# One kernel, four transformer layers: the setup block is emptied and its loads and weight folding are placed inside later blocks

## What was changed

The setup block is left with no instruction of an engine. The first layer issues its own loads at once: `x` of batch 0, the context and the constants on SyncE, and the small weights and columns on ScalarE's queue. The large weights are loaded after the first batch's query stacks are on their way. The folding runs between the steps 9 to 15 of the first attention and behind them: 24 one-column products of TensorE, six scalings on ScalarE with their low parts on VectorE, and two products that spread a shift over all rows. The cast of `sel48` moves to the first experts block, and M moves to the attention block of the third layer. The exponential's table is loaded ahead of the second query instead of behind it, the memset of `v_narrow` comes behind the first norm, and the memset of `weights` is in three parts. The class `Lead` has a new argument `ahead`, 0 by default.

```diff
+            raw_b = sb("w_wide_raw", [P, E_AT - B_AT])
+            raw_a = core.x14[:, :, :].rearrange("p t d -> p (t d)")
+            raw_small = core.vb1[:, 0:A_AT]
+            rep = sb("a1_shift", [P, P])
+            rep64 = sb("a2_shift", [NC, P])
+            gained = (("a1q", "a1gx"), ("a1k", "a1gy"), ("a1li2", "a1g3"), ("a2q", "a2gx"), ("a2li2", "a2g3"), ("a1v", "a1gy"))
+            shifts = (("a1q", "a1bx", P), ("a1k", "a1by", P), ("a1li2", "a1b3", P), ("a2q", "a2bx", P), ("a2li2", "a2b3", P),
+                      ("a2k", "a2by", NC))
+
+            def given(name):
+                if name in W64:
+                    return core.X(name)
+                at, w = SPLIT[name]
+                return raw_a[:, at - A_AT:at - A_AT + w] if at < B_AT else raw_b[:, at - B_AT:at - B_AT + w]
+
+            small = slice(0, A_AT)
+            s_cst = b.sem("load_consts")
+            s_col = b.sem("load_cols")
+            s_w64 = b.sem("load_w_ctx")
+            s_small = b.sem("load_w_small")
+            s_row0 = b.sem("load_rows_first")
+            s_wfo = b.sem("load_w_out")
+            s_wa = b.sem("load_w_attn")
+            s_rest = b.sem("load_rest")
+            s_small_hi = b.sem("w_small_hi")
+            s_small_lo = b.sem("w_small_lo")
+            s_th = b.sem("tanh")
+            s_bo = b.sem("out_bias")
+            s_identb = b.sem("ident_bf")
+            s_rep = b.sem("shifts_spread")
+            s_folded = b.sem("shift_products")
+            s_wh = b.sem("w_attn_hi")
...
+                if load and u == 0:
+                    pe.wait_ge(s_wfo, 16)
...
+                pe.wait_ge(s_w64, 16)
...
+            if load:
+                pe.wait_ge(s_cst, 16)
             lead.tensor(pe, 0)
+            if load:
+                pe.wait_ge(s_small_lo, 1)
             query(0)
             lead.tensor(pe, 1)
 
+            def shift_products(part):
+                if part == 0:
+                    pe.wait_ge(s_wa, 48)
+                    fold[0] = b.R.fill(pe, "fold")
+                for w, shift, rows in shifts[2 * part:2 * part + 2]:
+                    for m in range(4):
+                        k = {"a1q": 0, "a1k": 4, "a1li2": 8, "a2q": 12, "a2li2": 16, "a2k": 20}[w] + m
+                        mm = pe.matmul(fold[0][:, k:k + 1], given(w)[:, m * P:m * P + P], core.Cc(shift, 0, rows),
+                                       start=True, stop=True)
+                mm.then_inc(b.R.full if part == 2 else s_folded, 1)
+
+            def shift_rows(name, spread):
+                pe.wait_ge(s_rep, 2)
+                bank = b.R.fill(pe, name)
+                pe.matmul(bank, spread[:, :], given(name), start=True, stop=True).then_inc(b.R.full, 1)
+
+            fold = [None]
+
             def side(pe, i):
                 u, m = att.steps[i]
+                if load and i in (11, 12, 13):
+                    shift_products(i - 11)
...
+                pe.wait_ge(s_identb, 1)
             att.tensor_begin(pe, lambda pe: query(1))
             att.tensor(pe, side)
+            if load:
+                shift_rows("a1v", rep)
+                shift_rows("a2v", rep64)
             out(PAIR - 1)
...
+            if load:
+                for dst, name, width, sem in ((core.w64, "w64", 256, s_w64), (core.col, "col", N_COL, s_col)):
+                    a.dma_start(dst[:, 0:width], io[name][:, 0:width]).then_inc(sem, 16)
+                a.dma_start(raw_small, io["wsplit"][:, small]).then_inc(s_small, 16)
+                for name in ("L0bv", "L0bo"):
+                    at = ROW[name][0]
+                    a.dma_start(core.R(name), io["row"][:, at:at + D]).then_inc(s_row0, 16)
+                a.wait_ge(s_small, 16)
+                a.activation(core.wsmall[1][:, small], raw_small, ACT.Copy).then_inc(s_small_hi, 1)
+                a.wait_ge(s_col, 16)
+                a.activation(core.tg[:, :], core.col[:, COL["gx"][0]:COL["gx"][0] + 8], ACT.Tanh).then_inc(s_th, 1)
             bank = b.R.read(a, "k")
             a.activation(t.kp[:, 0, :, :].rearrange("p u n -> p (u n)").bitcast(F32R), bank[:, 0:PAIR * NKE], ACT.Identity,
                          bias=core.Cc(L + "bk")).then_inc(s_khi, 1)
-            for u in range(2):
-                lead.scalar_hi(a, u)
-                query(u)
+            lead.scalar_hi(a, 0)
+            query(0)
+            lead.scalar_hi(a, 1)
+            a.preload_act_table_set("natural_log_exp_and_others")
+            query(1)
+
+            def gains(k):
+                name, gain = gained[k]
+                a.wait_ge(s_folded, min(k // 2 + 1, 2))
+                if k >= 4:
+                    b.R.read(a, "fold")
+                a.activation(core.W(name, 1), given(name), ACT.Copy, scale=core.Cc(gain)).then_inc(s_wh, 1)
+
+            def spread(out, rows, shift):
+                a.activation(out[:, :], core.K("ident", 0, P, rows), ACT.Identity, scale=0.0, bias=core.Cc(shift, 0, rows))\
+                    .then_inc(s_rep, 1)
+
+            def shift_rows(name, out):
+                bank = b.R.read(a, name)
+                a.activation(out[:, :], bank, ACT.Copy).then_inc(b.R.free, 1)
 
             def side(a, i):
                 u, m = att.steps[i]
+                if load and i == 9:
+                    spread(rep, P, "a1by")
+                    spread(rep64, NC, "a2by")
+                if load and i in (12, 13, 14):
+                    gains(2 * (i - 12))
+                    if i < 14:
+                        gains(2 * (i - 12) + 1)
...
+            if load:
+                shift_rows("a1v", core.vb1)
+                gains(5)
+                shift_rows("a2v", core.vb2)
+                both = core.w64[:, W64["a2k"][0]:W64["a2k"][0] + 1024]
+                a.activation(both, both, ACT.Copy, scale=core.Cc("a2gy", 0, NC))
 
...
             stats(0)
+            if load:
+                v.wait_ge(s_col, 16)
+                v.wait_ge(s_small_hi, 1)
+                v.tensor_tensor(core.wsmall[0][:, small], raw_small, f32(core.wsmall[1][:, small]),
+                                ALU.subtract).then_inc(s_small_lo, 1)
+                v.wait_ge(s_cst, 16)
+                v.tensor_copy(core.identb[:, :], core.K("ident")).then_inc(s_identb, 1)
+                v.wait_ge(s_th, 1)
+                v.wait_ge(s_row0, 32)
+                v.tensor_scalar(core.R("L0bo"), core.R("L0bo"), core.tg[:, 0:1], None, ALU.mult).then_inc(s_bo, 1)
             bank = b.R.read(v, "k")
...
             stats(1)
+            lead.vector_lo(v, 0)
             bank = b.D.read(v, "v")
...
+            def gains(k):
+                name, gain = gained[k]
+                v.wait_ge(s_wh, k + 1)
+                v.scalar_tensor_tensor(core.W(name, 0), given(name), core.Cc(gain), f32(core.W(name, 1)), ALU.mult,
+                                       ALU.subtract)
+
+            def shifts_in():
+                bank = b.R.read(v, "fold")
+                v.tensor_copy(core.bias[:, :], bank[:, 0:24]).then_inc(b.R.free, 1)
+                b.R.done(v, "fold")
+                for k, name in ((8, "a1li2b"), (16, "a2li2b")):
+                    at, w = COL[name]
+                    v.tensor_tensor(core.bias[:, k:k + 4], core.bias[:, k:k + 4], core.col[:, at:at + w], ALU.add)
+
             def side(v, i):
                 u, m = att.steps[i]
+                if load and i == 13:
+                    shifts_in()
+                if load and i == 12:
+                    v.wait_ge(s_rest, 16 * 3)
+                    for name, k in (("L3bo", 3), ("L3fb", 7)):
+                        v.tensor_scalar(core.R(name), core.R(name), core.tg[:, k:k + 1], None, ALU.mult)
+                if load and i in (13, 14, 15):
+                    gains(2 * (i - 13))
+                    if i < 15:
+                        gains(2 * (i - 13) + 1)
...
             g.memset(f32(t.kc[:, :, :, :]), 1.0).then_inc(s_ones, 1)
-            g.memset(t.vv[:, :, :, :], 0.0).then_inc(s_zero, 1)
 
             def zero(slots):
                 return g.memset(t.p[:, slots, :, :], 0.0)
 
             def bias(u):
-                g.wait_ge(lead.s_n, u + 1)
+                lead.normed(g, u)
                 x = core.toks(core.x, u)
                 g.tensor_tensor(x, x, core.rows(L + "bo", NT), ALU.add).then_inc(s_xb, 1)
 
+            if load:
+                g.memset(core.ones2[:, :], 1.0)
+                g.wait_ge(s_cst, 16)
             lead.gpsimd(g, 0)
-            g.wait_ge(lead.s_n, 1)
-            zero(slice(0, 1))
+            lead.normed(g, 0)
+            g.memset(t.vv[:, :, :, :], 0.0).then_inc(s_zero, 1)
             lead.gpsimd(g, 1)
-            g.wait_ge(lead.s_n, 2)
-            zero(slice(1, 3)).then_inc(s_pz, 1)
+            lead.normed(g, 1)
+            for n in range(3):
+                ins = zero(slice(n, n + 1))
+            ins.then_inc(s_pz, 1)
             lead.gpsimd(g, 2)
+            g.wait_ge(att.s_kb, 1)
+            if load:
+                g.wait_ge(s_bo, 1)
```

(145 more changed lines are left out.)

6 lines of the change are left out of this document (2 added, 4 removed).

## The computation

```python
x = x + jnp.tanh(g_xattn[0]) * _L0_xattn_ref(_layernorm(x, axis=-1), ctx_512, ctx_512, L0_xattn_Wq, ...)
x = x + jnp.tanh(g_ffn[0]) * _L0_ffn_ref(_layernorm(x, axis=-1), L0_ffn_gate_w, ...)
x = x + jnp.tanh(g_xattn[1]) * _L1_xattn_ref(_layernorm(x, axis=-1), ctx_512, L1_xattn_ln1_g, ...)
...
x = x + jnp.tanh(g_ffn[3]) * _L3_ffn_ref(_layernorm(x, axis=-1), L3_ffn_w_freq_real, L3_ffn_w_freq_imag, L3_ffn_bias)

# inside _L1_xattn_ref, twice (a1: x on itself; a2: x on the context)
xn = _ln(x, lnx_g, lnx_b)
yn = _ln(y, lny_g, lny_b)
q = jnp.einsum('bsc,hcd->bhsd', xn, wq)
k = jnp.einsum('btc,hcd->bhtd', yn, wk)
v = jnp.einsum('btc,hcd->bhtd', yn, wv)
...
h = jax.nn.gelu(_ln(x_out, ln3_g, ln3_b) @ li2_w + li2_b, approximate=False)
```

## Where the time went without the edit

| what | value |
|---|---|
| time, median of 3 runs | 1420.91 us (1416.72 to 1421.23) |
| the profiled execution's own time | 1425.26 us |
| its span in the trace | 1423.6 us |
| mean granted TensorE clock | 0.863 of full speed |
| TensorE matmul busy | 1159.5 us (81%) |
| VectorE busy | 898.0 us (63%) |
| ScalarE busy | 669.8 us (47%) |
| GpSimd busy | 339.8 us (24%) |

### One profiled run, no edit

The page is one execution under the profiler, slowest core; times in us unless marked ns, Lnnn a source line. Parts: engine busy times, 40 slices in busy tenths (PEclk is TensorE's granted clock), DMA queues, the critical chain, the costliest instruction groups (busy, mean ns, idle before and its releaser), DMA issues. The chain is left out here.

```text
span 1423.6 us, 19208 instructions
## 1 busy us (share of the span) xinstructions
PE 1159.5 (81%) x6788; PEld 750.8 (53%) x6788; DVE 898.0 (63%) x2286; ACT 669.8 (47%) x1052; POOL 339.8 (24%) x309
## 2 busy tenths in 40 slices
PE   4688699995799888888987688888669988796894
PEld 3333587884344444444444455555447766483434
DVE  2763697996777776775653355443357755857645
ACT  1366554553266555555563257666333212422661
POOL 0321300000135343343344125343120000104112
PEclk9599799997699999999998668888879986795995
DMA  4310200002654432432400186340010000002011
GB/s 160 90 27 20 89 1 1 1 1 75 157 130 112 118 104 74 119 104 75 119 1 1 63 224 173 90 133 1 1 50 1 1 0 1 14 1 58 23 23 30
DMA packets 52239, 87.84 MB, mean 62 GB/s; under 512 B 9975, under 2 KB 15679, under 8 KB 51759
## 3 DMA queue, kind: packets, MB, share of 16 engines
q1 hardware_dynamic: 52143, 86.60, 22.7%
HBM read 51.84 MB, written 27.49 MB: 56 GB/s over the span
## 5 line engine op out<-in xcount | busy, mean ns | idle before, releaser
L1807 DVE TENSOR_REDUCE s_score_max<-banks 128x1 f32<-128x512 f32 x256 | 166.4, 684 | 83.8 <-PE banks L1466 83.3
L1662 ACT ACTIVATE s_weights<-banks 128x512 f32<-128x512 f32 x256 | 141.2, 595 | 128.4 <-PE banks L1484 126.5
L1466 PE MATMUL banks<-s_k_stack,s_q_stack 96*128 96x512 f32 x256 | 116.6, 466 | 38.9 <-DVE s_score_max L1807 21.5
L1763 POOL TENSOR_TENSOR s_masked<-s_weights,consts 128x512 f32<-128x512 f32 x64 | 82.0, 1282 | 231.1 <-ACT s_weights L1662 231.0
L1484 PE MATMUL banks<-s_q_stack,s_k_stack 104*128 104x512 f32 x256 | 116.8, 462 | 9.1 <-ACT s_weights L1662 4.2
L387 POOL TENSOR_TENSOR rstd<-var_eps,consts 128x4 f32<-128x4 f32 x28 | 29.4, 1050 | 305.2 <-DVE var_eps L381 304.6
L1484 PEld LDWEIGHTS banks<-s_q_stack,s_k_stack 104*128 104x128 f32 x256 | 50.1, 198 | 81.9 <-ACT s_weights L1662 56.5
L1327 POOL TENSOR_TENSOR rstd<-var_eps,consts 128x4 f32<-128x4 f32 x24 | 24.3, 1013 | 273.2 <-DVE var_eps L1319 155.1
L1466 PEld LDWEIGHTS banks<-s_k_stack,s_q_stack 96*128 96x128 f32 x256 | 53.1, 208 | 68.6 <-DVE s_score_max L1807 40.6
L1105 ACT ACTIVATE e_gate_silu<-e_gate_clipped 128x512 f32<-128x512 f32 x64 | 40.4, 631 | 70.5 <-DVE e_gate_clipped L1171 70.5
L1026 PEld LDWEIGHTS banks<-e_w,e_hidden 128*128 128x128 f32 x512 | 66.3, 192 | 7.9 <-issue 1.8
(11 more groups left out here) (421 smaller groups left out, 3003.4 us busy)
## 6 DMA issues: line engine op xcount, KB each, us to landing
s_q_stack<-qk_scratch SPq DMA_DIRECT2D x48, 256.0 KB, 4.2
s_k_stack<-qk_scratch SPq DMA_DIRECT2D x48, 256.0 KB, 6.5
w_q_stack<-qk_scratch SPq DMA_DIRECT2D x48, 256.0 KB, 4.3
qk_scratch<-w_q_parts SPq DMA_DIRECT2D x32, 256.0 KB, 2.4
qk_scratch<-normT_hi SPq DMA_DIRECT2D x26, 256.0 KB, 2.0
qk_scratch<-normT_lo SPq DMA_DIRECT2D x26, 256.0 KB, 2.3
L0x_q_stack<-L0x_q_parts SPq DMA_DIRECT2D x48, 64.0 KB, 2.0
qk_scratch<-s_weights SPq DMA_DIRECT2D x12, 256.0 KB, 2.4
```

Source lines behind the costliest of these rows:

```text
L1466: pe.matmul(bank, qs[0:STK, n % 3, lane, t * P:t * P + P], ks[0:STK, n % 3, lane, :], start=True, stop=True)\
L1662: a.activation(weights(i)[:, lane, :], bank, ACT.Exp, scale=scale).then_inc(b.A.free, 1)
L1763: g.tensor_tensor(pm[:, i % 2, :, :], weights(i)[:, :, kt * P:(kt + 1) * P], core.K("mask").unsqueeze(1).to_broadcast([P, 4, P]), ALU.mult ...
L1807: v.tensor_reduce(mx[:, n % 2, t, lane:lane + 1], bank, AX, ALU.max).then_inc(b.D.free, 1)
```

## Forecast, written ahead of the run

The prediction took the start as bound by a serial chain, not a busy engine: 1420.9 - 32.9 + 3.5 + 9 + 1 + 3 = 1404.5 us; likeliest 1404 us, range 1392 to 1414 us.

## On the chip

New time over old: 0.9864, so faster.

The changed kernel takes 1399.7 us (median of 4 runs, 1396.14 to 1402.73) against 1421.07 us for the kernel before in the same comparison: ratio 0.9864, 95% interval 0.9829 to 0.9899, so about 21 us faster. Its profiled execution has a span of 1400.4 us, 23.2 us under that of before, at a mean granted clock of 0.87.

A forecast was written before the change was run, and what follows sets the result against it.

The forecast's parts named there:

- serial setup ahead of the first layer: Kernel start: the first layer's loads begin near 0.7 us instead of 33.63 us, taking 32.9 us out of the path.
- The longer start of the first layer: First load to first scores, 20.1 us before: grows by an estimated 3.5 us through VectorE work and loads landing together.
- The folding between the steps: First attention, steps 11 to 14: 24 one-column products beside nearly full TensorE hide little; 9 of 10.55 us charged.
- Scalings have room beside them: Folding in the first attention: scalings on ScalarE and VectorE were said to have room; no separate charge.
- The work behind the last step: Folding behind the first attention's last step: runs while TensorE and others wait, charged 1 us.
- The cast in the experts and M in the third layer: Cast moved to the experts block and M to the third layer's attention: charged 3 us together.
- The granted clock at the start: Kernel start: clock expected to fall during the sparse start and return soon after the steps begin; no term.
- The path to a slower kernel: Half clock for 50 us of steps costs 18 us, folding 10 more: 1433 us; slower by over 0.3% given 0.03.

## Looking back

### Why the prediction was right, and where its steps missed

The prediction was 1404 us, in a range from 1392 to 1414, with 0.92 for faster; the kernel came to 1399.7 us. Direction and range held, and the mechanism that carries the gain was right. That the sum came so close was in part luck: misses of both signs met.

**The main cause: 32.8 us of serial setup ahead of the first layer are gone.** In the kernel before, the first layer's first load was issued at 33.63 us, in the changed one at 0.80 us. In that time the setup waited for its large weights until 13.6 us and then ran folding, M and casts one behind the other, with a barrier at the end. The late load of x is not what it was: with the setup kept and x and the context loaded inside it, the first scores came only 2.3 us earlier, and the time was unchanged (ratio 0.9998, 0.9967 to 1.0028). The step was predicted at 32.9 us and measured at 32.83 us. 22.9 of the 23.2 us by which the profiled spans differ are won by the end of the first layer's attention.

**The longer start of the first layer** was put at 3.5 us and measured +1.5 us (21.63 against 20.14 us from first load to first scores). The reciprocal root now waits for the constants, until 7.55 us, and VectorE has three operations more ahead of the keys. Part of it is paid back: spreading the keys takes 2.45 us, against 3.26 us before, when two additions of GpSimd ran beside it. With that the last wait ahead of the first scores is no longer the keys but the transfer of the query stacks.

**The folding between the steps: the charge of 9 us met a measured 8.8 us by luck.** The prediction took 10.55 us for the 24 products "at full clock" and let little of it hide. That little hides was right; the 10.55 us were wrong. In the steps the products hold TensorE for 5.6 us: 0.12 us a pass against 0.22 us in the setup, which had been at half clock. The windows print 1.00 for that stretch, and the prediction believed the column instead of the durations. The measured growth of steps 11 to 14 was 8.76 us in the profiled execution, with about 10 us of them at half clock; in another run with the same instructions there, and no fall of the clock, it was 5.07 us, and in a third, with 3.5 us at half clock, 6.06 us. So the folding costs 5.1 us at full clock, and the other 3.7 us go with the clock that this execution lost. The sum had no term for that. Why the clock falls there is open: the same products also ran without a fall, so they are not enough for it, but the three falls in runs with all 24 products came within 0.3 us of the end of a burst of them, and the two kernels without the folding had none in these steps.

"Scalings have room beside them" held in this kernel. Behind the burst at 97.65 us ScalarE runs two scalings, and the exponentials start 0.61 us behind the scores, against 0.55 us in a step of the kernel before that has nothing to wait for:

```profile
98.84 1.32 ACT L895 ACTIVATE w_attn_hi<-x_inner,cols 128x512 fp32r<-128x512 f32 x2
...
99.45 0.44 PE L536 MATMUL banks<-L0x_q_stack,L0x_k_stack 104*77 104x512 f32 x1
...
100.06 1.05 ACT L544 ACTIVATE L0x_weights<-banks 77x512 f32<-77x512 f32 x2
```

They fit because the burst holds up the scores meanwhile. With a quarter of the products the same scalings made the exponentials start 1.96 us behind the scores, 0.8 us later than in the kernel before.

**The work behind the last step** was charged 1 us and cost nothing: from the output product of step 14 to the experts block, 13.67 us before and 13.38 us after. It runs while ScalarE and VectorE make the last inverse.

**The cast in the experts and M in the third layer** were charged 3 us together and measured 6.7 us, the largest miss of a term in the profiled execution. The experts block grew by 1.1 us in the profiled execution (0.4 to 1.1 us over four runs). M cost 4.6 us in its block and 1.0 us in the one behind it. Only 2.3 us are the products; with them left out the block fell from 52.60 to 48.33 us, and the following one from 75.01 to 74.02 us. In three kernels with the products the block's second part had a granted clock of 0.68, in three without them 0.78. So about 2 us of what M cost in its block go with the clock, which stood at half speed for about 8 us more; the prediction had left that out. Why the clock falls earlier there was not tried.

**What the prediction left out: the fourth layer got 3.9 us shorter,** as it runs the same function. From its first norm to its first scores it went from 17.66 to 14.84 us. With the memset of `v_narrow` put back ahead of the norm it was 16.51 us, so 1.7 us come from the reciprocal root no longer waiting behind the memset; 0.8 us are the key spreading freed of GpSimd's additions. These 2.8 us repeat (17.66 us in two kernels with the old order, 14.84 to 14.85 us in three with the new one). The other 1.1 us, behind the first scores, lie inside the 119.8 to 122.0 us that this part took over the six traces. The prediction read the diff for the first layer alone.

**The granted clock at the start** came in part as forecast. The prediction expected a fall during the sparse start; there was none, since TensorE ran at half clock from its first products: 0.63 us for 512 columns at 14.37 us, in a window that prints 1.00, and 0.39 us at 39.15 us. The return came as expected, about 15 us behind the first scores (still 0.63 us at 36.98 us), and so it did in the kernel before, where the window from 60 to 70 us had 0.55 and the first scores stood at 53.77 us. That is why no term was needed. The path to a slower kernel, 50 us of steps at half clock, did not occur. The Trainium skill, in "TensorE: Matmul & The Clock Gate", Part 1, calls the throttled state the default, which activity releases. By that rule the kernel's first matmuls run at half speed whatever the column prints, and the trace agrees, by the 0.63 us at 14.37 us. The same section gives 426.7 ns from start to start for 512 columns in the cold state; the rows show 0.42 us (14.37 to 14.79).

The rest of the difference, -3.1 us in the second layer, whose code the change does not touch, is not explained by the change. This layer took 831.2 and 824.4 us in two kernels with the setup, and 827.9 to 829.3 us in four without it, so 3.1 us are inside what it varies by.

### What to carry to other kernels

A setup stage in front of a pipeline costs its whole chain, loads, folding and barrier, not only its busy time: let the first stage load what it needs, and move the rest behind it. Between steps that fill their engine the moved work still costs nearly its own time: here 5.1 of 5.6 us at full clock, and more where the clock fell. Price the moved work by its duration at the clock of its new place, and read the clock from the duration of a known shape, not from the column alone. When a diff touches a helper, go through all its callers: here the new order on GpSimd was worth 2.8 us in the second caller, more than the 1.5 us by which the first layer's start grew.

### What the runs showed of the hardware

- The granted clock is printed as 1.00 for the stretch ahead of the trace's first clock change, where matmuls ran at half speed: 0.63 us for 512 columns at 14.37 us in a window that says 1.00, and 0.22 us for a one-column pass that takes 0.12 us later.
- With the same instructions the clock lost 0, 3.5 or 10 us at half speed in the same steps of three runs; the first 3.5 us at half cost 1.0 us of time, the 10 us cost 3.7 us. In the third layer's attention it behaved alike in each of three runs with the twelve passes and in each of three without them, and the passes went with about 8 us more at half speed.
- Four VectorE operations on 312 columns took 1.25 us alone, 2.44 us beside a memset on GpSimd and 3.26 us beside GpSimd additions. The Trainium skill says in "SBUF — State Buffer", "Who interferes with whom", that VectorE operations such as `tensor_scalar` in their two-port modes and GpSimd contend for a shared pair of ports, and that one fully blocks the other. The trace agrees that VectorE is slowed, by up to 2.0 us here. A `tensor_scalar` of four columns that takes 0.17 us alone took 1.97 us when it started 0.3 us behind the start of a GpSimd memset, and ended with the memset.
